# Type biases added by VectorE and coefficients applied by ScalarE in the first relational layer of a graph network

### Which function is being tuned?

```python
seg = jnp.concatenate([edge_type * n + edge_index[0], (edge_type + R) * n + edge_index[1]])
srcs = jnp.concatenate([edge_index[1], edge_index[0]])
for l in range(N_LAYERS):                    # 2
    W, b = (rgcn_weights[l], rgcn_biases[l])
    agg = jax.ops.segment_sum(output[srcs], seg, num_segments=2 * R * n).reshape(2 * R, n, -1)
    hidden = output @ W[-1] + b[-1]
    for r in range(R):                       # 9 types
        for inv in (0, 1):
            s = r + R * inv
            msum = agg[s] @ W[s] + count[s] * b[s]
            hidden = 2.0 * (hidden + msum) / cnt[s]
    if l + 1 < N_LAYERS:
        hidden = jax.nn.relu(hidden)
    output = hidden
```

### What was edited?

In r1 alone (late is True) the biases are no longer a matmul: the weight matmuls start the bank themselves, and a tile bt holds each row's type bias, loaded once with a broadcast. VectorE adds bt to the bank and writes yt; ScalarE multiplies yt by the coefficients and writes y; VectorE then splits y as before. yt has two buffers. VectorE's and ScalarE's steps have a new order, and TensorE waits for VectorE's add (ya_raw, yb_raw) before it writes a bank anew. The preparation of the bias matmuls (b4, b12, q12) falls away. In r2 nothing changes.

```diff
+        if late:
+            bt = t("bt", [P, TILES, D])
+            yt = t("yt", [P, 2, TILES, D])
...
+                    if late:
+                        sp.dma_start(bt[:, c, :], rows.unsqueeze(1).to_broadcast([PER, CAP, D])).then_inc(w_in, 16)
...
# VectorE
+                def with_bias(part, out):
+
+                    if part == 0:
+                        V.tensor_tensor(out[:, 0:2, :], ps_y[:, 0, 0:2 * P].rearrange("p (c d) -> p c d", c=2), bt[:, 0:2, :], ALU.add)
+                        return V.tensor_tensor(out[0:SPARE, 2, :], ps_y[0:SPARE, 0, 2 * P:3 * P], bt[0:SPARE, 2, :], ALU.add)
+                    return V.tensor_tensor(out[:, 3:5, :], ps_y[:, 1, 0:2 * P].rearrange("p (c d) -> p c d", c=2), bt[:, 3:5, :], ALU.add)
...
+                def late_step(j, q, quad):
+                    whole = not isinstance(j, int)
+                    more = whole or j + 1 < NS
+                    nxt = (q + 1) % QUAD
+                    v.wait_ge(ysp_in[q], quad * 16 + 16)
+                    pieces(j, q, slice(0, 3), ya_up, ya_rest, ya_sb)
+                    v.wait_ge(yb_ps, j + 2)
+                    with_bias(1, yt[:, q % 2, :, :]).then_inc(yb_raw, 1)
+                    if more:
+                        if whole or j >= 1:
+                            v.wait_ge(closed, j)
+                        selections(j + 1, nxt, FIRST)
+                    pieces(j, q, slice(3, 5), yb_up, yb_rest, yb_sb)
+                    if whole or j >= 1:
+                        out(j - 1, (q - 1) % QUAD, quad if q else quad - 1)
+                    if more:
+                        selections(j + 1, nxt, SECOND)
+                        v.wait_ge(ya_ps, j + 3)
+                        with_bias(0, yt[:, nxt % 2, :, :]).then_inc(ya_raw, 1)
...
# ScalarE
+                def weighted(j, q, tiles, raw, up):
+                    act.wait_ge(raw, j + 1)
+                    if not isinstance(j, int) or j >= QUAD:
+                        act.wait_ge(closed, j - 3)
+                    for c in tiles:
+                        n = P if c != 2 else SPARE
+                        ins = C.activation(y[0:n, q, c, :], yt[0:n, q % 2, c, :], ACT.Copy,
+                                           scale=at_of(rw, j)[0:n, TILES + c:TILES + c + 1])
+                    ins.then_inc(up, 1)
...
+                def late_step(j, q, quad):
+                    whole = not isinstance(j, int)
+                    more = whole or j + 1 < NS
+                    own_turned(j)
+                    weighted(j, q, FIRST, ya_raw, ya_up)
+                    if whole or j >= 1:
+                        hidden(j - 1, q - 1)
+                    if more:
+                        copy_a(j + 1)
+                    weighted(j, q, SECOND, yb_raw, yb_up)
+                    if more:
+                        scaled(j + 1, (q + 1) % QUAD, quad if q < QUAD - 1 else quad + 1)
+                        copy_b(j + 1)
...
# TensorE
                     for k in range(PER if c != 2 else 2):
                         ins = M.matmul(out[k * CAP:(k + 1) * CAP, :], x[:, k * CAP:(k + 1) * CAP], wall[:, first_group + k, :],
-                                       start=False, stop=c == (2, 2, 1, 1)[k] or c == 4)
+                                       start=late, stop=late or c == (2, 2, 1, 1)[k] or c == 4)
...
-                    bias_b()
+                    if not late:
+                        bias_b()
...
+                    if late and (whole or j >= 1):
+                        pe.wait_ge(yb_raw, j)
                     product_b(j)
...
-                    if more:
+                    if more and not late:
                         bias_a()
...
+                        if late:
+                            pe.wait_ge(ya_raw, j + 1)
                         product_a(j + 1)
```

More of the change, by code:

```diff
@@ L2348, in relational @@
     idx, rw = res["idx"], res["rw"]
-    NSET = 5
+    late = not last
+    NSET = 3 if late else 5
     sems = []
@@ L2367, in relational @@
         wself = t("wself", [D, D])
[L2368 to L2374, removed]
+        if late:
+            bt = t("bt", [P, TILES, D])
+            yt = t("yt", [P, 2, TILES, D])
+        else:
+            b4 = t("b4", [PER, TILES, D])
+            b4p = t("b4p", [PER, 3, TILES, D], BF16)
+            b4r = t("b4r", [PER, TILES, D])
+            b12 = t("b12", [3 * PER, TILES, D], BF16)
+            q4 = t("q4", [PER, P])
+            q4b = t("q4b", [PER, P], BF16)
+            q12 = t("q12", [3 * PER, P], BF16)
         bs = t("bs", [1, D])
@@ L2412, in relational @@
         w_in, moved, consts, split, gate = sem("w_in"), sem("moved"), sem("consts"), sem("split"), sem("gate")
-        q4_step, passed = sem("q4_step"), sem("passed")
+        q4_step, passed, ya_raw, yb_raw = sem("q4_step"), sem("passed"), sem("ya_raw"), sem("yb_raw")
         own_in, c9_in, ysp_in, res_in, st_out = (
@@ L2448, in _ @@
                 for c, d_, t_ in ((0, 1, 0), (1, 1, 4), (3, 0, 0), (4, 0, 4)):
-                    sp.dma_start(b4[:, c, :], bias[d_ * R + t_:d_ * R + t_ + PER, :]).then_inc(w_in, 16)
-                sp.dma_start(b4[0:1, 2, :], bias[2 * R - 1:2 * R, :]).then_inc(w_in, 16)
-                sp.dma_start(b4[1:2, 2, :], bias[R - 1:R, :]).then_inc(w_in, 16)
+                    rows = bias[d_ * R + t_:d_ * R + t_ + PER, :]
+                    if late:
+                        sp.dma_start(bt[:, c, :], rows.unsqueeze(1).to_broadcast([PER, CAP, D])).then_inc(w_in, 16)
+                    else:
+                        sp.dma_start(b4[:, c, :], rows).then_inc(w_in, 16)
+                for q, k in ((0, 2 * R - 1), (1, R - 1)):
+                    if late:
+                        sp.dma_start(bt[q * CAP:(q + 1) * CAP, 2, :], bias[k:k + 1, :].to_broadcast([CAP, D])).then_inc(w_in, 16)
+                    else:
+                        sp.dma_start(b4[q:q + 1, 2, :], bias[k:k + 1, :]).then_inc(w_in, 16)
                 sp.dma_start(bs[:, :], bias[KK:KK + 1, :]).then_inc(w_in, 16)
@@ L2459, in _ @@
                 for k in range(3):
-                    sp.dma_start(b12[k * PER:(k + 1) * PER, :, :], b4p[:, k, :, :]).then_inc(moved, 16)
-                    sp.dma_start(q12[k * PER:(k + 1) * PER, :], q4b[:, :]).then_inc(moved, 16)
+                    if not late:
+                        sp.dma_start(b12[k * PER:(k + 1) * PER, :, :], b4p[:, k, :, :]).then_inc(moved, 16)
+                        sp.dma_start(q12[k * PER:(k + 1) * PER, :], q4b[:, :]).then_inc(moved, 16)
                     sp.dma_start(b9[3 * k:3 * k + 3, :], bsp[0:1, :, :]).then_inc(moved, 16)
@@ L2495, in _ @@
                 G = nc.gpsimd
[L2496 to L2502, removed]
+                if not late:
+                    G.memset(q4[:, :], 1.0).then_inc(q4_step, 1)
+                    pool.wait_ge(q4_step, 1)
+                    G.affine_select(out=q4[:, :], in_=q4[:, :], compare_op=ALU.is_ge, fill=0.0, base=0,
+                                    pattern=[[1, P]], channel_multiplier=-CAP).then_inc(q4_step, 1)
+                    pool.wait_ge(q4_step, 2)
+                    G.affine_select(out=q4[:, :], in_=q4[:, :], compare_op=ALU.is_ge, fill=0.0, base=CAP - 1,
+                                    pattern=[[-1, P]], channel_multiplier=CAP).then_inc(consts, 1)
                 def gather(to_, at, done):
@@ L2539, in _ @@
                 V.memset(xres[:, :, :], 0.0).then_inc(consts, 1)
-                V.memset(b4[:, :, :], 0.0).then_inc(consts, 1)
+                if not late:
+                    V.memset(b4[:, :, :], 0.0).then_inc(consts, 1)
                 v.sem_inc(o_free, 1)
@@ L2549, in link @@
                     v.wait_ge(chain, n[0])
[L2551 to L2554, removed]
+                if not late:
+                    V.tensor_copy(q4b[:, :], q4[:, :])
+                for a, r, o in ((bs, bsr, bsp),) if late else ((b4, b4r, b4p), (bs, bsr, bsp)):
+                    sl = (slice(None), slice(None)) if a is bs else (slice(None), slice(None), slice(None))
+                    pk = lambda k: o[:, k, :] if a is bs else o[:, k, :, :]
                     link(V.tensor_copy(pk(0), a[sl]))
@@ L2567, in products @@
                                            w[:, 3:5].unsqueeze(2).to_broadcast([P, 2, D]), ALU.mult)
[L2569 to L2572, removed]
+                def with_bias(part, out):
[3 more added lines that the diff above has]
+                    return V.tensor_tensor(out[:, 3:5, :], ps_y[:, 1, 0:2 * P].rearrange("p (c d) -> p c d", c=2), bt[:, 3:5, :], ALU.add)
+                if late:
+                    v.wait_ge(ya_ps, 1)
+                    link(with_bias(0, ysp))
+                    V.tensor_tensor(ysp[:, 0:2, :], ysp[:, 0:2, :], precoef[:, 0:2].unsqueeze(2).to_broadcast([P, 2, D]), ALU.mult)
+                    V.tensor_scalar(ysp[0:SPARE, 2, :], ysp[0:SPARE, 2, :], precoef[0:SPARE, 2:3], None, ALU.mult).then_inc(pre_y, 1)
+                    v.wait_ge(yb_ps, 1)
+                    link(with_bias(1, ysp))
```

(30 more changed lines are left out.)

### Where does the old version spend its time?

One profiled execution on the slowest core, in us unless ns is written; L12 is line 12 of the kernel. 1 busy time (PEld: TensorE's weight loads), 2 busy tenths in 40 slices (PEclk: granted clock), 3 DMA queues, 4 the chain that ended last, 5 costly groups with the idle time before them and its releaser, 6 DMA issues. The chain is left out here.

```text
span 3657.6 us, 92848 instructions
## 1 busy us (share of the span) xinstructions
PE 3173.4 (87%) x28902; PEld 1980.7 (54%) x28903; DVE 2654.9 (73%) x8293; ACT 1567.8 (43%) x4194; POOL 2160.8 (59%) x2211
## 2 busy tenths in 40 slices
PE   5685859479999999996999999999979998777777
PEld 4564658345555555553555555555545554444444
DVE  4648989656666666664888888888845554788888
ACT  3340024123333333331555555555523333566666
POOL 0177600167766667663776666666467776556554
PEclk9999955589999999997999999999989999999999
DMA  0000010133333333332444444444356665566665
GB/s 15 1 2 2 13 51 2 37 85 107 105 104 103 104 104 104 103 105 76 128 134 132 132 132 131 132 132 132 108 137 179 178 174 155 167 186 188 188 187 165
DMA packets 306614, 404.27 MB, mean 111 GB/s; under 512 B 81675, under 2 KB 274447, under 8 KB 306351
## 3 DMA queue, kind: packets, MB, share of 16 engines
q1 hardware_dynamic: 236495, 280.69, 23.9%
q0 software_dynamic: 69984, 121.88, 15.5%
HBM read 291.24 MB, written 110.96 MB: 110 GB/s over the span
## 5 line engine op out<-in xcount | busy, mean ns | idle before, releaser
L2505 POOL DMA_INDIRECT r_xg<-in_x,n_idx x655 | 641.1, 979 | 261.4 <-issue 232.4
L2505 POOL DMA_INDIRECT r_xg<-dram_h,n_idx x655 | 634.7, 969 | 268.9 <-issue 238.1
L2790 PE MATMUL r_ps_h<-r_sel,r_y 128*128 128x384 bf16 x2620 | 725.0, 326 | 0.1
L2972 POOL DMA_INDIRECT k_xg<-dram_hs,n_gi x328 | 313.8, 957 | 237.2 <-PE k_ps_h L3183 111.3
L2790 PE MATMUL r_ps_h<-r_sel,r_yr 128*128 128x384 bf16 x1310 | 427.4, 326 | 0.0
L3178 PE MATMUL k_ps_h<-k_sel,k_xg 128*128 128x384 bf16 (+1 forms) x786 | 259.5, 330 | 178.9 <-DVE k_x L3035 105.6
L2972 POOL DMA_INDIRECT k_xg<-dram_x,n_gi x328 | 319.1, 973 | 148.7 <-issue 94.3
L2576 DVE TENSOR_SCALAR r_sel<-r_iota,n_rw 128x384 bf16<-128x384 f16 x1310 | 359.3, 324 | 33.1 <-DVE r_outb L2607 30.9
L2790 PEld LDWEIGHTS r_ps_h<-r_sel,r_y 128*128 128x128 bf16 x2620 | 256.5, 98 | 184.7 <-DVE r_y L2584 29.3
L1555 POOL DMA_INDIRECT dram_slots<-b_recs,b_rowi x196 | 215.8, 1101 | 225.5 <-DVEq L1679 163.5
L2670 ACT ACTIVATE r_tb<-r_ps_t 128x256 f32<-128x256 f32 x264 | 101.7, 385 | 566.7 <-PE r_ps_t L2756 564.3
(11 more groups left out here) (397 smaller groups left out, 6863.0 us busy)
## 6 DMA issues: line engine op xcount, KB each, us to landing
dram_h<-r_outb SPq DMA_DIRECT2D x131, 192.0 KB, 2.0
r_xin<-dram_h SPq DMA_DIRECT2D x131, 192.0 KB
dram_x<-r_outb SPq DMA_DIRECT2D x131, 192.0 KB, 2.0
k_xin<-dram_x SPq DMA_DIRECT2D x131, 192.0 KB
dram_hs<-k_outb SPq DMA_DIRECT2D x131, 192.0 KB
k_xin<-dram_hs SPq DMA_DIRECT2D x131, 192.0 KB
k_xres<-dram_x SPq DMA_DIRECT2D x131, 192.0 KB
r_xin<-in_x SPq DMA_DIRECT2D x130, 192.0 KB
```

What stands on the lines that cost most here:

```text
L2505: G.indirect_dma_start(to_, None, gathered[0:sh.N, :], bass.IndirectOffsetOnAxis(ap=at, axis=0)) \
L2790: ins = M.matmul(acc, piece, sel[:, h, c, :], start=False, stop=c == last_tile and k == 2)
L2972: G.indirect_dma_start(xg[:, i % 2, c, :], None, gathered[0:sh.N, :], bass.IndirectOffsetOnAxis(ap=gi[:, i, c:c + 1], axis=0)).then_inc(do ...
```

### What were the times without the change?

| what | value |
|---|---|
| median of 3 runs | 3659.24 us (3657.75 to 3660.27) |
| the profiled execution's own time | 3659.38 us |
| its span in the profile | 3657.6 us |
| TensorE busy | 3173.4 us, 87% |
| VectorE busy | 2654.9 us, 73% |
| GpSimd busy | 2160.8 us, 59% |
| ScalarE busy | 1567.8 us, 43% |

### What did the forecast say?

TensorE bounded the kernel before; afterwards VectorE's 6.71 us round, locked with TensorE's 6.62, gives 6.75 us a strip. 131 x 0.28 = 37 us less, plus 1 to 2 us from preparation, gives 3621 us, between 3601 and 3654.

### What happened to the run time?

Faster: a run takes 1.8% less time than it did.

After the change the kernel takes 3593.89 us (median of 4 runs, 3592.48 to 3594.61), before it 3658.49 us on the same chip: a ratio of 0.9822, 95% interval 0.9805 to 0.9839. The spans of the profiled executions are 3590.8 and 3657.6 us.

What follows compares the result with a forecast made beforehand.

Steps and rivals of the forecast that it cites:

- the worth of the bias matmuls: TensorE, first relational layer: taking off the three bias matmuls saves 0.28 + 0.13 = 0.41 us a strip, 54 us over 131 strips.
- VectorE's new round: VectorE, first relational layer: its round, with adds going over ScalarE and back, comes to 5.43 + 0.98 + 0.3 = 6.71 us.
- TensorE sets the pace: First relational layer before the change: TensorE, busy for the whole 300 us, sets the pace by its instructions, 7.03 us a strip.
- TensorE's own work: TensorE, first relational layer after the change: alone it would need 7.03 - 0.41 = 6.62 us a strip.
- ScalarE's three multiplies: ScalarE, each strip: three multiplies like its existing ones add 3 x 83.3/255 = 0.98 us to VectorE's round.
- the two handovers: Between VectorE and ScalarE, each strip: going over and returning adds about 0.2 us, an estimate.
- a wait in the second half: VectorE, each strip: the second half waits 0.1 us for its own two multiplies on ScalarE.
- the trip: VectorE to ScalarE and back, each strip: 0.98 us of multiplies, about 0.2 of handovers, 0.1 of second-half waiting.
- work and gaps: VectorE, each strip: all but its 1.60 us wait for the transposed rows is work and gaps, 5.43 us, and stays.
- The two rounds were to lock together: First relational layer: TensorE's 6.62 us and VectorE's 6.71 lock together, so a strip takes 6.75 us.
- The preparation: Preparation of the biases: being shorter, it may give 1 to 2 us.
- The rival: First relational layer: hops follow one another, second half's multiplies (0.65 us) unhidden; strip 7.2 us, kernel 3682 us; chance of slower 0.15.

### Why was the prediction too cautious?

The kernel was forecast at 3621 us, between 3601 and 3654, and took 3593.89: the direction was right, and so was the reason, time taken off TensorE; the gain, 64.6 us, was larger than the 37 to 39 forecast. Two terms were mis-sized, the worth of the bias matmuls (0.41 us a strip forecast, 0.54 measured) and VectorE's new round (6.71 us forecast, 6.39 measured); the second made the forecast hand the pace from TensorE to VectorE, which did not come.

**The main cause of the gain is the time of the three bias matmuls on TensorE, 0.54 us a strip.** With nothing but these matmuls left out of the old kernel, in its old order, it took 3586.48 us, 1.9% less, and every strip 6.49 us instead of 7.03. With the matmuls put back into the new kernel it took 3660.22 us, as before the change, at 7.03 us a strip. So the new order and the work given to ScalarE bring nothing; they let the matmuls go without a new price, almost.

**TensorE sets the pace: right for the kernel before, and it still holds after the change, where the forecast had given it up.** The forecast had TensorE's own work at 6.62 us a strip and VectorE's round, longer, at 6.71. After the change three strips of four take TensorE's 6.49 us, as in the old order without the matmuls, and taking away a fifth of GpSimd's gathers left them there.

**The matmuls' worth was mis-sized: 0.41 us forecast, 0.54 measured.** The forecast counted from the start of a bias matmul to the start of what came next, 0.28 us for the pair ahead of the hidden rows' transposes and 0.13 for the third. But the bias pair also starts late: in the timeline before, the last scatter matmul starts at 1209.77 and the bias pair at 1210.03, 0.26 us later, where one scatter matmul follows another after 0.16. Without the pair, the transposes come 0.16 us behind the scatter in place of 0.53: 0.37 us saved where 0.28 was counted. The transposes themselves, which had followed the pair, take 0.05 less, and the third bias matmul gives 0.12. Against 131 strips the missing 0.13 us is 17 us. The gap was in the trace before, on the row of weight loads; its waits in 900 to 1500 us were:

```profile
PEld r_ps_y L2760 <- issue: 27.3, 86, 0.3
PEld r_ps_y L2764 <- issue: 27.0, 85, 0.3
...
PEld r_ps_o L2803 <- issue: 14.7, 86, 0.2
```

The row of weight loads stood idle 0.32 us before the pair's first load (L2760), as long before the third bias matmul's (L2764), and 0.17 us before the transposes' load behind the pair (L2803). After the change, the transposes' load (PEld L2886) starts at 1207.84, in the same hundredth of a microsecond as the last scatter matmul and 0.16 us ahead of its own matmul, and no such wait is listed for it. The Trainium skill ("TensorE: Matmul & The Clock Gate", Architectural detail: the array is 16× 32×32, not 1× 128×128) says that TensorE's queue can pull weight loads ahead of matmuls in flight. The load at 1207.84 agrees with that; why the bias matmuls' loads were not pulled ahead, no run here shows.

**VectorE's round was sized too long: 6.71 us forecast, 6.39 measured** in three strips of four with TensorE and GpSimd relieved (no product of the own rows, a gather less), 6.61 in the fourth, 6.44 on average. The forecast had 0.98 us for ScalarE's three multiplies, 0.2 for the two handovers and 0.1 for a wait in the second half; the last two came from no row. Measured in that relieved kernel are 116.0/93 = 1.25 us of waiting in the first half, of which the multiplies are 0.99 (by the timeline after the change), and 13.3/93 = 0.14 in the second half: 1.39 us for 1.28, so the trip was sized well. What failed is the other term. All of VectorE's time except its one big wait was taken as work and gaps, 5.43 us, but in the old order that held two smaller waits, by the groups of the trace before, 900 to 1500 us:

```profile
L2582 DVE TENSOR_TENSOR r_yr<-r_y 128x384 f32<-128x384 f32 x85 | 47.9, 563 | 9.0
...
L2566 DVE TENSOR_TENSOR r_y<-r_ps_y,n_rw 128x256 f32<-128x256 f32 x85 | 35.9, 423 | 11.5 <-issue 4.5 <-PE r_ps_y L2770 3.7
```

These are 11.5/85 = 0.14 us before the second half's multiply and 9.0/85 = 0.11 before the first half's first subtraction. The add of the 64-row tile is also shorter than its multiply was, 272 ns for 333. Together that is 0.31 us less, and with the trip's 0.11 us more the sum would be 6.51 us for the 6.44 measured on average; the last 0.07 is not accounted for.

**The two rounds were to lock together: nearly nothing of it.** The forecast added 0.13 us a strip to TensorE's own pace; measured are 841.49/129 = 6.52 us for 6.49. The 0.03 is one strip in four that takes 6.61 us. The delay is seen first at VectorE's copy-out of the transposed rows, which in the first strip of each unrolled four comes some 0.2 us late, before the change too:

```profile
1210.89 0.56 DVE L2607 COPY r_outb<-r_ps_o 128x384 f32<-128x384 f32 x1 [1.58 <-PE r_ps_o L2803]
...
1218.13 0.56 DVE L2607 COPY r_outb<-r_ps_o 128x384 f32<-128x384 f32 x1 [1.79 <-PE r_ps_o L2803]
```

Before the change VectorE had over 1 us of idle time behind it, and the delay stayed hidden; now 0.10 us is left between the rounds, and the other 0.12 reach TensorE. In the kernel with the matmuls left out and the old order, where VectorE still has idle time, no strip is longer than 6.50, and this kernel reaches strip 130 from strip 1 in 837.6 us, for 841.5 after the change: the price of the trip over ScalarE and the new order is 3.9 us for the whole layer. Why the copy-out is late was not found. With a gather less it came 0.10 us late instead of 0.21, and the fourth strip took 6.54 us, so the gathers have a part in it.

**The preparation: 1 to 2 us forecast, and the runs allow no finer figure.** The two traces show 3.5 us at the second strip's start, 2.9 of it at TensorE's first transposes, in front of which six small loads of 0.58 to 0.70 us to issue and the split of the biases fall away. But this start varies by as much from run to run: with the old preparation the transposes began at 745.33, 744.12 and 743.47 us (the kernel before, the matmuls put back, the matmuls left out), with the new one at 742.40, 741.98 and 743.80 us. The means are 1.6 us apart.

**The rival did not come.** It was a strip of 7.2 us and a slower kernel, for which the second half's two multiplies on ScalarE had to stand in VectorE's way. After the change VectorE waits 7.1/46 = 0.15 us a strip ahead of the subtraction that needs them, 0.06 of it for ScalarE (1200 to 1500 us):

```profile
L2615 DVE TENSOR_TENSOR r_yr<-r_y 128x256 f32<-128x256 f32 x46 | 19.6, 425 | 7.1 <-ACT r_y L2750 2.9
```

Together, by the two traces: the layer gave 64.95 us from its strip 1 to its strip 130, 0.50 us a strip for 0.28 forecast, the time ahead of strip 1 gave 3.5, and the rest took 1.7 back: 66.8 us of span, for 64.6 between the medians of the runs.

### What carries over to other kernels?

What a matmul costs on a TensorE that is never idle is the distance between its neighbours' starts less the distance that they would have without it, and not its own duration or the stretch from its start on: look at the weight loads' idle time too. A pace is told by the period of a repeated instruction, never by a busy share of 100%, which was the same at 7.03 and at 6.49 us a strip. Before a trip over another engine is called dear, look whether the idle time that it eats is there on every pass, the odd slow one included: here VectorE's big wait was 1.60 us a strip, the shorter strip alone brought it down to 111.4/93 = 1.20 (matmuls left out, old order), the trip of 1.25 us used that and the smaller waits up, and the 0.10 us left over was too little for a delay of 0.2 us in one pass of four.

### What did the hardware show that was not expected?

The first weight load of few rows behind the scatter's loads of 128 rows came late: before the change those of 12 rows (the pair's first and the third bias matmul's), after it that of 9 rows for the matmul that opens each strip (b9), each with some 0.32 us of idle time ahead of it (27.3/86, 27.0/85 and 29.2/92). The transposes' load of 128 rows, in the same place behind the scatter, shows none, and neither does the b9 matmul's load before the change, which followed another load of few rows. Few rows are not the only such case: in the trace before there are also 14.5/86 = 0.17 us where loads of 32 columns follow loads of 128 (L2770), and 17.1/86 = 0.20 where loads of 128 columns follow those of 32 (L2796). So the waits stand where the shape of the loads changes; whether the shape makes them was not tried.

GpSimd looked like a limit and was none for three strips in four. After the change it shows 229.9 us of gathers in 300 us, 140.5/461 = 0.305 us between any two, and no wait for another engine, which can be taken for an engine at its limit; with a gather less these strips stayed at 6.49 us, and the fourth went from 6.61 to 6.54.
